# Cross attention: the two key tiles of a head's probabilities are summed on GpSimd, and one product of ones makes each denominator

## The chip, the cores and the metric

The kernel runs on one core of a Trainium2 chip. The metric is the device time of one execution in microseconds; the times below are a median over runs. The engines are called PE (TensorE, products), VectorE (DVE in the profile), ScalarE (ACT), GpSimd (POOL) and SyncE (SP, which issues transfers).

## The reference

A decoder layer over a batch of 16 sequences of 256 tokens, 256 wide, float32: a self attention with its feed forward network (16 heads of 16), a cross attention to a context of the same size with its feed forward network (8 heads of 32), and a mixture of 8 experts that gives each token to the expert with the nearest centroid. What the change touches is the softmax of the cross attention:

```python
scores = jnp.einsum('bqhd,bkhd->bhqk', Q, K) * scale
attn1 = jax.nn.softmax(scores, axis=-1)
attn2 = jax.nn.softmax(scores - 1.0, axis=-1)
lam = jax.nn.sigmoid(lambda_param)
attn = attn1 - lam * attn2
attn_out = jnp.einsum('bhqk,bkhd->bqhd', attn, V).reshape(B, Sq, D_MODEL)
attn_out = attn_out @ Wo
```

The two softmaxes are equal, since a constant shift cancels, so the kernel computes one and multiplies by 1 - lam (in the weights `w1o`). The denominator of a query is the sum of the exponentials over all 256 keys.

## The kernel before

**Stages and turns.** The work on a batch is cut into stages: P loads, A is the self attention with its network, B the cross attention, D its network, C the norms, the rows and the nearest centroid of the result. A turn runs each stage once, each on another batch: A on batch a, B on a-1, D on a-2, C on a-3. `PHASES` (line 138) lists 20 turns: turn 0 has P alone, turn 1 adds A, turn 2 adds B, turn 3 D, and turns 4 to 15 run all of them in a loop; turn 16 has no P, turn 17 (B, D, C) no A, and so on. Behind the turns come the routing and the tiles of the experts. B runs in turns 2 to 17, 16 times.

**Order.** Nothing schedules at run time. Each engine has its instructions in the order in which its function `turn` writes them, and waits on semaphores. For the attention part of a turn all engines follow the list `PLAN` (lines 77 to 81), and take from it what is theirs: a "score" entry is products of PE and exponentials of ScalarE, and for A a multiplication by a bias table on VectorE (line 1358); "weigh" is PE's products of the probabilities with the values; "out" is an eighth of D's last product; "norm" is VectorE's division by the denominators (`normalised`, line 1202). Behind the list, PE goes on to A.wo (output product of the self attention, line 1869), eighth 6 of D's product, B.wo (output product of the cross attention, line 1875), the transposes of A.z, eighth 7, and the network of A.

**PSUM banks.** A job has a fixed bank (`BANK_OF`). `claim` waits until the job that had the bank before has been read, `full` waits for a job's products, `taken` for its reading.

**Cross attention of a batch.** Scores are made transposed, keys on the partitions: a head has two key tiles of 128, each by 256 queries. ScalarE's exponential (line 862) puts a head's two tiles into one of six slots of `b_p` in SBUF. Weigh B n (n = 0, 1; line 1714) serves four heads; each has 32 of PE's columns, so the four products of a group run beside each other. For each key tile there are two groups of four: values times probabilities into the left half of the bank, and a block of ones times probabilities into the right half, which makes the denominators on 32 rows per head. The bank sums over the key tiles. That is four groups, 16 products, per weigh. The signal `b_p_used` says that the slots were read: ScalarE waits for it before heads 6 and 7, SyncE before it loads `w11_low` into the same space, VectorE before it normalises. VectorE's normalisation of B (lines 1220 to 1228) is a transpose of the denominators, a reciprocal, a transpose back and a product; B.wo on PE waits for it with `taken` for B.o0 and B.o1.

**GpSimd** works in its own `turn` (line 1011): low parts for A, then D's residual (lines 1028 to 1034), then line 1039, which waits for A's sums of squares of this turn, and the norms of all stages.

`b_ctxT` and `b_xT` hold the transposed context and input of B; PE reads them early in the turn, for k, v and q, and they are rewritten in the next turn.

Of the kernel before, what the change touches and what calls it, by code (L numbers as in the profile page):

```python
# [27 lines left out]
ALU = mybir.AluOpType  # L28
# [5 lines left out]
T = S // P  # L34
# [34 lines left out]
def a_s(*heads):  # L69
    return ("score", "A", heads)  # L70
# [5 lines left out]

PLAN = [a_s(0, 1), a_s(2, 3), ("lengths", "C", 0), ("out", "D", 0), ("out", "D", 1), ("rows", "C", 0)]
PLAN += [b_s(0, 1, 2, 3), ("weigh", "A", 0), ("distances", "C", 0), ("out", "D", 2), ("expert", "C", 0)]
PLAN += [a_s(4, 5), a_s(6, 7), ("weigh", "B", 0), a_s(8, 9), a_s(10, 11), ("weigh", "A", 1), ("out", "D", 3)]
PLAN += [a_s(12, 13), a_s(14, 15), ("weigh", "A", 2), ("out", "D", 4), b_s(4, 5, 6, 7), ("weigh", "A", 3)]  # L80
PLAN += [("out", "D", 5), ("weigh", "B", 1), ("norm", "A", 0), ("norm", "A", 1), ("norm", "B", 0), ("norm", "B", 1)]

# [91 lines left out]
def _build(nc, d, ctx):  # L174
# [43 lines left out]
    def taken(eng, turn, job, lone=False):  # L218

        wait(eng, bank_free[BANK_OF[job]], turn.used(job) + 1, lone)  # L220
# [196 lines left out]
    def flat(ap):  # L417
# [19 lines left out]
        "a_p_used": H0 // GROUP, "a_rec": 3 * C, "a_ms": T, "a_rz": 2, "a_xy": 1, "a_zhi": 1, "a_hhi": 4,  # L437

        "b_loaded": 16, "b_stats": T, "b_mv": T, "b_norm": 2, "x1_kept": 1, "x1_kept2": 1, "b_xl": T, "b_hi": 2,
        "b_p_used": H1 // GROUP, "b_rec": 3 * C, "b_stats2": T, "b_mv2": T, "b_norm2": 2, "b_q": T, "b_qb2": 2, "d_qhi": 1,  # L440

        "c_stats": T, "c_mv": T, "c_norm": 2, "c_gain": T, "c_x2": T, "c_stats2": T,
        "c_mv2": T, "c_norms": 10, "c_xs": T, "c_rows": 2 * T, "c_stored": 32, "c_nx": T, "c_tmp": T,
# [20 lines left out]

    def tok(t):
        return slice(t * P, (t + 1) * P)

    block = ctx.enter_context(nc.Block())
    ctx.enter_context(nc.allow_non_contiguous_dma(reason="a few vectors laid over partitions, once"))
# [468 lines left out]
    def _(pool):  # L938
# [18 lines left out]
        def mask_bias():  # L957


            for q in range(H0 // GROUP):  # L960
                pool.wait_ge(s_exp, q + 1)
                heads = slice(GROUP * q, GROUP * q + GROUP)
                for at in (P, S):
                    part = eb[:, heads, at:at + P]
                    pool.affine_select(out=part, in_=part, compare_op=ALU.is_gt, fill=0.0, base=0,
                                       pattern=[[0, GROUP], [1, P]], channel_multiplier=-1).then_inc(s_masked, 1)
                pool.wait_ge(s_masked, 3 * q + 2)
                pool.memset(eb[:, heads, P:SCOLS:S], 1.0).then_inc(s_masked, 1)
            pool.wait_ge(s_later, LATER_LOADED)
            pool.tensor_tensor(vecs[:, B1], vecs[:, B1], vecs[:, FB2], ALU.add).then_inc(s_masked, 1)  # L970
            pool.wait_ge(s_masked, 3 * H0 // GROUP + 1)
# [39 lines left out]
        def turn(it):  # L1011
            A, Bb, Dd, Cc = (st in it.stages for st in "ABDC")
            a, b, dd, c = (it.batch(st) for st in "ABDC")
            if A:
                for t in range(T):
                    after(pool, "a_hi", a, 2 * t + 2)
                    hat = a_hat[:, t].rearrange("p (h d) -> p h d", d=D0)
                    for slot in (2, 3):
                        ins = pool.tensor_tensor(a_split[:, t, H0:, slot, :], hat[:, H0:], a_split[:, t, H0:, 0, :],  # L1019
                                                 ALU.subtract)  # L1020
                    ins.then_inc(sig["a_lo_k"], 1)
                if Dd:
                    after(pool, "a_lo_q", a)
            if Dd:
                if Cc:
                    after(pool, "c_stats", c)
                after(pool, "b_q", dd)
                pool.tensor_tensor(d_q[:], b_q[:], over_t(vecs[:, G1]), ALU.mult).then_inc(sig["b_qb2"], 1)
                after(pool, "b_qb2", dd, 1)
                pool.tensor_tensor(d_q[:], d_q[:], over_t(vecs[:, B1]), ALU.add).then_inc(sig["b_qb2"], 1)  # L1030
                if Cc:
                    after(pool, "c_x2", c)
                after(pool, "x1_kept", dd)
                pool.tensor_tensor(x1_keep2[:], x1_keep[:], over_t(vecs[:, B2]), ALU.add).then_inc(sig["x1_kept2"], 1)
            if it.first == 1:
                mask_bias()
            if A:
                after(pool, "a_ms", a)
                pool.tensor_scalar(a_rz[:, 0], a_ms[:], 1.0 / D, 1e-6, ALU.mult, ALU.add).then_inc(sig["a_rz"], 1)  # L1039
                after(pool, "a_rz", a, 1)  # L1040
                power(a_rz[:, 1], a_rz[:, 0], "a_rz")
                after(pool, "a_kept", a)
                pool.tensor_tensor(x_keep[:], x_keep[:], a_xl[:], ALU.add).then_inc(sig["a_xy"], 1)
            if Bb:
                after(pool, "b_mv2", b)
                layer(b_mv2, b_rs2, "b_norm2", b, 1e-5)
            if "P" in it.stages:
                p = it.batch("P")
                after(pool, "a_mv", p)
                layer_then_rms(a_mv, a_sc, "a_norms", p, 1e-5)  # L1050
            if Dd:
                after(pool, "c_mv", dd)
                layer(c_mv, c_rs, "c_norm", dd, 1e-5)
            if A:
                after(pool, "b_mv", a)
                layer(b_mv, b_rs, "b_norm", a, 1e-5)
            if Dd:
                after(pool, "c_mv2", dd)
                layer_then_rms(c_mv2, c_sc, "c_norms", dd, 1e-5)
# [537 lines left out]
    def _(pe):  # L1597
        mm = nc.tensor.matmul

        def product(out, lhsT, rhs, first=True, last=True, **kw):  # L1600
            return mm(out, lhsT=lhsT, rhs=rhs, start=first, stop=last, **kw)  # L1601
# [38 lines left out]
        def rows_out(it, job, xT, w, of_tile=tok):  # L1640

            ps = claim(pe, it, job)
            for t in range(T):
                for c in range(C):
                    ins = product(ps[:, t * D:(t + 1) * D], xT[:, c, of_tile(t)], w[:, c, :], c == 0, c == C - 1)
            ins.then_inc(f_sem(job), 1)
# [52 lines left out]
        def weigh(it, st, n):  # L1699


            if st == "A":
                c_, par = n // 2, n % 2
                job = f"A.o{c_}"
                ps = claim(pe, it, job) if par == 0 else bank[BANK_OF[job]]
                after(pe, "a_p", it.batch("A"), GROUP * (n + 1))
                slot = GROUP * n % NPA
                for kt, cols in ((0, slice(0, S)), (1, slice(S, SCOLS))):
                    at = slice(par * S, par * S + cols.stop - cols.start)
                    for j in range(GROUP):  # L1710
                        ins = product(ps[32 * j:32 * j + 32, at], a_v[:, kt, GROUP * n + j], a_p[:, slot + j, cols],
                                      par == 0 and kt == 0, False, skip_group_check=True, tile_position=(0, 32 * j))
                ins.then_inc(sig["a_p_used"], 1)
            else:
                job = f"B.o{n}"
                ps = claim(pe, it, job)
                taken(pe, it, f"B.s{GROUP * n + GROUP - 1}")
                for kt in range(T):
                    for half in range(2):
                        for j in range(GROUP):  # L1720
                            h = GROUP * n + j
                            lhs = ones[:, 0:D1] if half else b_v[:, kt, h * D1:(h + 1) * D1]
                            ins = product(ps[32 * j:32 * j + 32, half * S:(half + 1) * S], lhs, b_p[:, h % NPB, kt],
                                          kt == 0 and half == 0, False, skip_group_check=True,
                                          tile_position=(0, 32 * j))
                ins.then_inc(sig["b_p_used"], 1)

        def turn(it):
            A, Bb, Dd, Cc = (st in it.stages for st in "ABDC")
# [116 lines left out]
            for what, st, n in plan_of(it):  # L1846
                if st not in it.stages:
                    continue
                if what == "score":
                    if st == "B" and n[0] == 0:  # L1850
                        taken(pe, it, "B.max")
                        taken(pe, it, "B.v")
                        taken(pe, it, "B.k")
                        taken(pe, it, "B.q_")
                    if st == "B":
                        scores_b(it, n)
                    else:
                        scores_a(it, n)
                if what == "weigh":
                    weigh(it, st, n)  # L1860
                if what == "out":
                    out_eighth(n)
                if what == "rows":
                    turn_rows()
                if what == "distances":
                    distances()
            if A:
                after(pe, "a_rec", a)
                rows_out(it, "A.wo", a_yT, w0o, lambda t: tok(T - 1 - t))
            if Dd:  # L1870
                out_eighth(6)
            if Bb:
# [182 lines left out]
```

## Time and profile before

| | before |
|---|---|
| median of 3 runs | 1298.75 us (1298.19 to 1299.41) |
| profiled execution, first to last instruction | 1292.8 us |
| PE, matmuls | 1185.8 us busy, 92% |
| PE, weight loads | 945.4 us, 73% |
| VectorE | 845.0 us, 65% |
| ScalarE | 626.6 us, 48% |
| GpSimd | 417.6 us, 32% |
| one steady turn (turn 10) | 59.09 us |

The profile is of one execution and shows its span; the time of a run is taken around it, and the median lies 6 us above the span. Matmuls are pipelined: the busy time of one contains the fill of the array, so the pace at which they start tells their cost. In the timeline a row merges neighbouring instructions of one kind; a product of 32-bit floats gives two records.

### The profile page before, as it was taken

The numbers are of one execution on the slowest core, as the hardware profiler recorded it, in microseconds if no ns is written. First come the engines' busy times: TensorE is split into PE (matmuls) and PEld (weight loads), VectorE is DVE, ScalarE is ACT, GpSimd is POOL, SyncE is SP. The second block draws the span as 40 slices with busy tenths as digits, with TensorE's granted clock in tenths as the row PEclk, the third lists the DMA queues.
The fourth block names the chain that finished last, engine by engine and source line by source line (L and its number), as shares of the span: only waits on it lengthen the run. The fifth ranks groups of instructions, "written<-read, shape, count | busy, mean of one in ns | idle before, by whom it ended". The sixth has DMA issues, their size and how long they took to land.

```text
span 1292.8 us, 29943 instructions
## 1 busy us (share of the span) xinstructions
PE 1185.8 (92%) x9698; PEld 945.4 (73%) x9699; DVE 845.0 (65%) x2166; ACT 626.6 (48%) x1296; POOL 417.6 (32%) x711
## 2 busy tenths in 40 slices
PE   5487999999999999999999999999999726999998
PEld 3274778787777878787877778787877614888886
DVE  4727668677777777786777777776865664333332
ACT  3427355564647474655646474746553541222222
POOL 2310314142322314141423223141502413555554
PEclk9598999999999999999999999999999856999999
DMA  8502530303030321303030312213037401222221
GB/s 267 142 1 115 228 115 17 116 16 114 16 114 28 102 81 49 128 18 114 16 114 16 114 39 90 86 44 130 9 115 271 169 33 37 73 70 77 68 77 46
DMA packets 51769, 112.30 MB, mean 87 GB/s; under 512 B 7333, under 2 KB 38863, under 8 KB 44944
## 3 DMA queue, kind: packets, MB, share of 16 engines
q1 hardware_dynamic: 45456, 96.81, 22.0%
q0 software_dynamic: 5616, 14.43, 3.8%
q10 hardware_dynamic: 656, 0.52, 0.1%
q8 instruction: 25, 0.41, 0.1%
q14 instruction: 16, 0.13, 0.0%
HBM read 89.72 MB, written 22.94 MB: 87 GB/s over the span
## 4 chain that ended last, share of the span: by engine, by line
PE 75%; DVE 12%; ACT 5%; issue 5%; POOL 1%; DMA 1%; SPq 0%; DVEq 0%; ACTq 0%; POOLq 0%
PE bank L1601 68%; PE bank L1636 3%; DVE a_p L1358 2%; PE bank L1802 2%; ACT shared L862 2%; PE bank L1983 1%; ACT a_p L857 1%; DVE up_low L1168 1%; PE bank L1950 1%; DVE b_ql L1258 1%; DVE a_split L1285 1%; DVE a_split L1286 1%; DVE a_split L1284 1%; DVE a_ss L1295 1%; POOL shared L975 1%
## 5 line engine op out<-in xcount | busy, mean ns | idle before, releaser
L1601 PE MATMUL bank<-shared 128*128 128x256 f32 (+4 forms) x1728 | 319.1, 375 | 25.0 <-DVE shared L1528 12.2
L1601 PEld LDWEIGHTS bank<-shared 128*128 128x128 f32 (+2 forms) x1728 | 220.1, 166 | 85.5 <-issue 31.3
L1358 DVE TENSOR_TENSOR a_p<-a_p,eb 128x385 f32<-128x385 f32 x256 | 125.9, 555 | 74.2 <-ACT a_p L857 74.2
L1039 POOL TENSOR_SCALAR a_rz<-a_ms 128x2 f32<-128x2 f32 x16 | 3.1, 192 | 405.5 <-ACT a_sq L889 405.5
L857 ACT ACTIVATE a_p<-bank 128x385 f32<-128x385 f32 x256 | 105.1, 503 | 42.7 <-PE bank L1601 42.6
L1564 DVE TENSOR_TENSOR shared<-bank,shared 128x512 f32<-128x512 f32 x39 | 27.0, 691 | 94.1 <-ACT shared L924 94.1
L862 ACT ACTIVATE shared<-bank 128x512 f32<-128x512 f32 x128 | 66.1, 602 | 36.1 <-PE bank L1601 36.1
L1321 DVE TENSOR_REDUCE shared<-bank 128x2 f32<-128x512 f32 x128 | 79.4, 682 | 1.2 <-PE bank L1601 1.2
L1019 POOL TENSOR_TENSOR a_split<-a_sq,a_split 128x256 f16<-128x256 f32 x64 | 42.8, 700 | 103.0 <-ACT a_split L807 103.0
L1601 PE MATMUL bank<-down,shared 128*128 x312 | 73.7, 379 | 0.8 <-ACT shared L926 0.8
L1601 PEld LDWEIGHTS bank<-down,shared 128*128 128x128 f32 x312 | 59.0, 189 | 10.0 <-issue 1.0
L1601 PE MATMUL bank<-a_p,a_v 128*32 128x256 f32 (+1 forms) x1024 | 58.5, 347 | 7.9 <-DVE a_p L1358 6.2
L924 ACT ACTIVATE shared<-bank 128x512 f32<-128x512 f32 x39 | 23.3, 597 | 85.1 <-PE bank L1601 85.1
L1601 PE MATMUL bank<-w_low,a_hT_hi 128*128 128x256 f32 x224 | 62.9, 281 | 0.0
L1601 PE MATMUL bank<-w_hi,a_hT_low 128*128 128x256 f32 x224 | 62.6, 279 | 0.0
L1601 PE MATMUL bank<-w_hi,a_hT_hi 128*128 128x256 f32 x224 | 62.5, 279 | 0.0
L1091 POOL DMA_INDIRECT out_rows<-shared x39 | 39.5, 1013 | 70.6 <-DVE shared L1574 62.9
L975 POOL TENSOR_TENSOR shared<-shared,mhalf 128x2 f32<-128x2 f32 x80 | 58.1, 726 | 12.7 <-POOL shared L1007 6.6
L1601 PE MATMUL bank<-w0qk,a_xnT 128*128 128x512 f32 x128 | 60.0, 612 | 0.7 <-ACT a_xnT L750 0.7
L1601 PE MATMUL bank<-d_qT_hi,w_hi 128*128 128x256 f32 x256 | 58.1, 309 | 1.8 <-DVE d_qT_low L1179 1.8
L895 ACT ACTIVATE a_hT_hi<-bank 128x512 fp32r<-128x512 f32 x56 | 33.6, 599 | 52.8 <-PE bank L1601 52.8
L1601 PE MATMUL bank<-up_hi,m_xhi 128*128 x156 | 53.0, 421 | 0.3 <-issue 0.3
(251 smaller groups left out, 2928.9 us busy)
## 6 DMA issues: line engine op xcount, KB each, us to landing
w_low<-low_w SPq DMA_DIRECT2D x44, 1024.0 KB, 4.8
up<-in_L_ffn_up_w SPq DMA_DIRECT2D x8, 1024.0 KB, 14.4
x_in<-in_x SPq DMA_DIRECT2D x16, 256.0 KB, 2.7
shared<-in_ctx SPq DMA_DIRECT2D x16, 256.0 KB, 3.0
rows_x<-shared SPq DMA_DIRECT2D x16, 256.0 KB, 5.9
rows_skip<-shared SPq DMA_DIRECT2D x16, 256.0 KB, 6.2
down<-in_L_ffn_down_w SPq DMA_DIRECT2D x8, 512.0 KB, 12.4
toep<-a_hT SPq DMA_DIRECT2D x1, 3072.0 KB, 10.2
```

What stands on the lines that cost most here:

```text
L857: nc.scalar.activation(a_p[:, head % NPA], ps[:, 0:SCOLS], ACT.Exp).then_inc(e_sem(f"A.s{head}"), 1)
L862: nc.scalar.activation(b_p[:, head % NPB].rearrange("p t s -> p (t s)"), ps[:], ACT.Exp).then_inc(e_sem(f"B.s{head}"), 1)
L895: nc.scalar.activation(flat(a_hT_hi[:, 2 * n:2 * n + 2]), ps[:], ACT.Relu).then_inc(sig["a_hhi"], 1)
L975: pool.tensor_tensor(out, in_, mhalf[:, 0:out.shape[-1]], ALU.pow).then_inc(sig[name], 1)
L1019: ins = pool.tensor_tensor(a_split[:, t, H0:, slot, :], hat[:, H0:], a_split[:, t, H0:, 0, :], ALU.subtract)
L1091: pool.indirect_dma_start(out=d["out"], out_offset=bass.IndirectOffsetOnAxis(ap=m_token[:, u], axis=0), in_=m_out[:, u], in_offset=None, b ...
L1321: dve.tensor_reduce(b_nm[:, n // 4, :, n % 4, 0:1], ps[:].rearrange("p (m s) -> p m s", s=S), AX_X, ALU.max, negate=True).then_inc(e_sem(f ...
L1358: tt(a_p[:, n_ % NPA], a_p[:, n_ % NPA], eb[:, n_], ALU.mult).then_inc(sig["a_p"], 1)
L1564: tt(m_h[:, u], bank[2 + 2 * u][:], m_sg[:, u], ALU.mult).then_inc(mig[u]["m_h"], 1)
L1601: return mm(out, lhsT=lhsT, rhs=rhs, start=first, stop=last, **kw)
L1636: ins = nc.tensor.transpose(ps[:, c * S + t * P:c * S + (t + 1) * P], x[:, t, c * P:(c + 1) * P], ident[:])
L1802: ins = nc.tensor.transpose(ps[:, g * P:(g + 1) * P], a_split[:, t, h:h + 2].rearrange("p h s d -> p (h s d)"), ident16[:])
```

## The change

A head's two key tiles are added on GpSimd (`tensor_tensor`, 128x256), head by head, into a quarter of `b_ctxT` or `b_xT`, which are free by then. PE multiplies the ones by this sum: one group of four products for each n in place of two. The group is no longer part of weigh B n but a job of its own, `denominators_b`: for n = 0 a new entry "ones" in `PLAN` behind weigh A 1, for n = 1 behind A.wo. Each of its four products waits for the sum of its head (`b_sum`). `b_p_used` is signalled behind these products instead of at the end of weigh B. The adds stand in GpSimd's queue behind line 1034 and ahead of line 1039; those of heads 4 to 7 wait until the first denominators are made, since they write over the sums of heads 0 to 3.

```diff
-PLAN += [a_s(4, 5), a_s(6, 7), ("weigh", "B", 0), a_s(8, 9), a_s(10, 11), ("weigh", "A", 1), ("out", "D", 3)]
+PLAN += [a_s(4, 5), a_s(6, 7), ("weigh", "B", 0), a_s(8, 9), a_s(10, 11), ("weigh", "A", 1), ("ones", "B", 0), ("out", "D", 3)]
...
+    def summed(eng, batch, n, j):
+
+        after(eng, "b_sum", batch, GROUP * n + j + 1)
+
+    def key_sum(j):
+
+        return (b_ctxT, b_xT)[j // 2][:, j % 2]
...
+            if Bb:
+                for h in range(H1):
+                    taken(pool, it, f"B.s{h}")
+                    if h == GROUP:
+                        after(pool, "b_p_used", b, 1)
+                    pool.tensor_tensor(key_sum(h % GROUP), b_p[:, h % NPB, 0], b_p[:, h % NPB, 1], ALU.add
+                                       ).then_inc(sig["b_sum"], 1)
...
                 for kt in range(T):
-                    for half in range(2):
-                        for j in range(GROUP):
-                            h = GROUP * n + j
-                            lhs = ones[:, 0:D1] if half else b_v[:, kt, h * D1:(h + 1) * D1]
-                            ins = product(ps[32 * j:32 * j + 32, half * S:(half + 1) * S], lhs, b_p[:, h % NPB, kt],
-                                          kt == 0 and half == 0, False, skip_group_check=True,
-                                          tile_position=(0, 32 * j))
-                ins.then_inc(sig["b_p_used"], 1)
+                    for j in range(GROUP):
+                        h = GROUP * n + j
+                        product(ps[32 * j:32 * j + 32, 0:S], b_v[:, kt, h * D1:(h + 1) * D1], b_p[:, h % NPB, kt],
+                                kt == 0, False, skip_group_check=True, tile_position=(0, 32 * j))
+
+        def denominators_b(it, n):
+
+            ps = bank[BANK_OF[f"B.o{n}"]]
+            for j in range(GROUP):
+                summed(pe, it.batch("B"), n, j)
+                ins = product(ps[32 * j:32 * j + 32, S:2 * S], ones[:, 0:D1], key_sum(j), False, False,
+                              skip_group_check=True, tile_position=(0, 32 * j))
+            ins.then_inc(sig["b_p_used"], 1)
...
             if A:
                 after(pe, "a_rec", a)
                 rows_out(it, "A.wo", a_yT, w0o, lambda t: tok(T - 1 - t))
+            if Bb:
+                denominators_b(it, 1)
             if Dd:
                 out_eighth(6)
```

## Rows read from the trace of the kernel before

**Rows 1.** The page, chain that ended last: share of the span by engine.
```profile
PE 75%; DVE 12%; ACT 5%; issue 5%; POOL 1%; DMA 1%; SPq 0%; DVEq 0%; ACTq 0%; POOLq 0%
```
**Rows 2.** Windows, turn 10: length, then busy us per engine (PE, PEld, DVE, ACT, POOL), PE clock, DMA.
```profile
561.62:620.71 59.09, 58.61 (x543) 46.59 (x541) 45.21 (x117) 33.42 (x73) 17.46 (x35) 1.00 0.20 71
```
**Rows 3.** Timeline of PE, turn 10: start, busy us, engine, line, operation, out and in.
```profile
590.40 0.61 PE L1601 MATMUL bank<-shared,ones 128*32 128x256 f32 x8
590.83 0.61 PE L1601 MATMUL bank<-shared 128*32 128x256 f32 x8
...
592.43 0.86 PE L1601 MATMUL bank<-a_p,a_v 128*32 128x256 f32 x16
593.22 1.13 PE L1601 MATMUL bank<-shared 128*128 128x256 f32 x4
594.29 0.51 PE L1601 MATMUL bank<-a_qk 64*128 64x256 f16 x8
```
**Rows 4.** Timeline of VectorE, turn 10: bias multiplications of heads 4-7 and 12-15.
```profile
590.40 1.97 DVE L1358 TENSOR_TENSOR a_p<-a_p,eb 128x385 f32<-128x385 f32 x4 [0.41 <-ACT a_p L857]
...
595.26 1.97 DVE L1358 TENSOR_TENSOR a_p<-a_p,eb 128x385 f32<-128x385 f32 x4 [0.51 <-ACT a_p L857]
```
**Rows 5.** Timeline of ScalarE, turn 10: exponentials of cross attention's heads 0-3 and 4-7.
```profile
586.85 2.06 ACT L862 ACTIVATE shared<-bank 128x512 f32<-128x512 f32 x4 [0.26 <-PE bank L1601]
...
597.92 2.06 ACT L862 ACTIVATE shared<-bank 128x512 f32<-128x512 f32 x4 [1.54 <-PE bank L1601]
```
**Rows 6.** Timeline of PE, turn 10: weigh B 1, A.wo, eighth 6 with B.wo, A.z.
```profile
600.04 0.64 PE L1601 MATMUL bank<-shared 128*32 128x256 f32 x8 [0.29 <-ACT shared L862]
...
601.90 1.99 PE L1601 MATMUL bank<-w0o,a_yT 128*128 128x256 f32 x8
603.73 2.75 PE L1601 MATMUL bank<-shared 128*128 128x256 f32 x12
606.32 0.60 PE L1636 MATMUL bank<-ident,a_xl 128*128 128x128 f32 x4
```
**Rows 7.** Timeline of VectorE, turn 10: end of A's normalisation, last step of B.o1.
```profile
600.01 0.42 DVE L1214 TENSOR_TENSOR shared<-shared 128x256 f32<-128x256 f32 x1
600.47 0.45 DVE L1218 STREAM_TRANSPOSE a_yT<-shared 128x256 f32<-128x256 f32 x1
...
603.53 0.42 DVE L1228 TENSOR_TENSOR shared<-bank,shared 128x256 f32<-128x256 f32 x1
```
**Rows 8.** Timeline of PE, turn 17 (no stage A): weigh B 1's last group to B.wo.
```profile
1006.02 0.64 PE L1601 MATMUL bank<-shared,ones 128*32 128x256 f32 x8
1006.59 1.13 PE L1601 MATMUL bank<-shared 128*128 128x256 f32 x4
1008.45 2.83 PE L1601 MATMUL bank<-shared 128*128 128x256 f32 x12 [0.72 <-issue]
```
**Rows 9.** GpSimd: two groups (busy us, mean ns, idle before), one timeline row of turn 10.
```profile
L1028 POOL TENSOR_TENSOR shared<-shared 128x512 f32<-128x512 f32 x16 | 20.7, 1294 | 47.4 <-DVE a_split L1338 47.4
...
L970 POOL TENSOR_TENSOR shared<-shared 128x256 f32<-128x256 f32 x1 | 0.7, 724 | 4.8 <-DMA shared<-in_L_ffn_scale 4.8
...
608.54 0.19 POOL L1039 TENSOR_SCALAR a_rz<-a_ms 128x2 f32<-128x2 f32 x1 [25.40 <-ACT a_sq L889]
```
**Rows 10.** Timeline of turn 1: GpSimd and VectorE beside each other.
```profile
30.61 4.43 POOL L1019 TENSOR_TENSOR a_split<-a_sq,a_split 128x256 f16<-128x256 f32 x4 [13.28 <-ACT a_split L807]
...
32.94 1.57 DVE L1153 TENSOR_TENSOR eb<-eb,shared 128x1024 f32<-128x1024 f32 x1
...
35.62 1.22 DVE L1153 TENSOR_TENSOR eb<-eb,shared 128x1024 f32<-128x1024 f32 x1
```
**Rows 11.** Timeline of PE, start of turn 18: two idle times, and what ran behind.
```profile
1014.07 0.66 PE L1636 MATMUL bank<-ident,shared 128*128 128x128 f32 x4 [2.79 <-DVE shared L1199]
1016.56 0.76 PE L1601 MATMUL bank<-d_qT_hi,w_hi 128*128 128x256 f32 x2 [1.83 <-DVE d_qT_low L1179]
...
1021.81 0.53 PE L1601 MATMUL bank<-d_qT_hi,w_hi 128*128 128x256 f32 x2
```

More of the change, by code:

```diff
@@ L439, in _build @@
         "b_loaded": 16, "b_stats": T, "b_mv": T, "b_norm": 2, "x1_kept": 1, "x1_kept2": 1, "b_xl": T, "b_hi": 2,
-        "b_p_used": H1 // GROUP, "b_rec": 3 * C, "b_stats2": T, "b_mv2": T, "b_norm2": 2, "b_q": T, "b_qb2": 2, "d_qhi": 1,
+        "b_p_used": H1 // GROUP, "b_sum": H1, "b_rec": 3 * C, "b_stats2": T, "b_mv2": T, "b_norm2": 2, "b_q": T, "b_qb2": 2, "d_qhi": 1,
         "c_stats": T, "c_mv": T, "c_norm": 2, "c_gain": T, "c_x2": T, "c_stats2": T,
@@ L1860, in turn @@
                     weigh(it, st, n)
+                if what == "ones":
+                    denominators_b(it, n)
                 if what == "out":
```

## Prediction

> **What bounds the kernel now.** I read the chain of work that ended last first: three quarters of the span hang on PE [rows 1]. Then the busy time by stretch, over one turn of the loop: PE is busy 58.61 of 59.09 us, and the granted clock is 1.00, so the steady turn is a queue of PE instructions with almost no hole [rows 2]. So the question is, instruction by instruction, where PE's queue would stand after the edit. For that I read the timeline of PE through the two "weigh B" jobs of turn 10, and the same stretch on VectorE and ScalarE. The durations of matmuls are a trap here: a group of four products (eight records) of ones is shown as 0.61 us, but matmuls overlap. What counts is the pace: the next group starts 0.43 us after it, 590.40 to 590.83 [rows 3].
>
> **Part 1, what is removed.** Each batch loses two of its four groups of ones, 2 x 0.43 = 0.86 us of PE's queue, over 16 batches 13.8 us. That is the most that the edit can give; if all of it reached the end the time would be 1285.
>
> **Part 2, the first half of a turn.** The group taken out of weigh B 0 stands ahead of weigh A 1, and so does the one that is moved behind it. Weigh A 1 starts at 592.43 [rows 3]. VectorE's four multiplications of heads 4 to 7 run from 590.40 for 1.97 us, to 592.37 [rows 4]: weigh A 1 starts 0.06 us after them, so PE waits for VectorE there. Those multiplications hang on scores that PE issued before weigh B 0, so nothing that is cut out of weigh B 0 makes them earlier. Both groups (0.86 us) turn into wait: gain 0. But the group that is kept is now put behind the wait, between weigh A 1 and the next eighth of D.out (593.22), and costs its 0.43 us there: the scores of heads 12 to 15 go from 594.29 to 594.72 [rows 3]. VectorE's last four multiplications follow those scores by 0.97 us (595.26) and go with them, to 595.69 [rows 4]; so do cross attention's second scores, their exponentials (597.92 to 598.35) [rows 5] and weigh B 1 (600.04 to 600.47) [rows 6]. First half: +0.43 us a turn.
>
> **Part 3, the second half.** Weigh B 1 is now two groups: 600.47 + 0.86 = 601.33, where PE could go on to A.wo, against 601.90 before [rows 6]. But A.wo needs VectorE's normalisation of A, whose last step ran 600.47 + 0.45 = 600.92 before [rows 7] and is moved by 0.43 to 601.35. So A.wo starts at about 601.41, unless the adds on GpSimd slow VectorE (part 4). A.wo holds PE 603.73 - 601.90 = 1.83 us [rows 6]; then come the second denominators, at 603.24.
>
> What is behind them decides. VectorE's normalisation of B.o1 waits for the denominators, and B.wo waits for it. Before, four groups and A.wo and an eighth of D.out lay in PE's queue between: VectorE was done with B.o1 at 603.53 + 0.42 = 603.95 [rows 7], and PE reached B.wo at 603.73 + 4/12 of 2.75 = 604.65 [rows 6], 0.7 us later. After, only the eighth of D.out (0.92 us) covers it. The trace shows this very case once, in turn 17, which has no stage A: last group of weigh B 1 at 1006.02, eighth of D.out at 1006.59, B.wo only at 1008.45 after an idle of 0.72 [rows 8]. From the start of the last group to B.wo that is 2.43 us. So B.wo starts at 603.24 + 2.43 = 605.67 instead of 604.65: **+1.02 us a turn**. Behind VectorE's new wait its residual add for A.wo is queued (0.69 us); the transposes of A.z, which need it, come 606.32 - 604.65 = 1.67 us after B.wo [rows 6], so it is hidden. What follows on all engines hangs on B.wo and A.z and moves with them; I see no hole on PE behind them that could take the shift back (0.48 us of idle in the whole turn [rows 2]).
>
> **Part 4, the adds on GpSimd.** Eight a batch. An add of 128x256 took 724 ns on GpSimd, the only one of that size; with twice the columns 1294 ns, half of which is 647 [rows 9]. I take 0.65, as sixteen rows stand behind it. GpSimd is idle 25.4 us ahead of L1039 in this stretch [rows 9], and all that it does later waits for work after A.wo. Sums 0 to 3 follow the exponentials that began at 586.85 and ended at 588.91 [rows 5]: the first can start at about 587.5, four take 2.6, done at 590.1, and are wanted at 593.22. Sums 4 to 7 start at about 598.35 + 0.6 + 0.1 = 599.05, done at 601.65, wanted at 603.24. Even at the slowest price in the trace, four in 4.43 us [rows 10], they end at 591.9 and 603.5, about when they are wanted. So the adds cost PE nothing by being late.
>
> They can cost by being beside VectorE. In the setup, GpSimd's four subtractions of 128x256 took 4.43 us while VectorE worked on operands from SBUF, and VectorE's L1153 took 1.57 us beside them, against 1.22 where it began with GpSimd idle [rows 10]. So a VectorE instruction that meets GpSimd there loses some 0.35 us. In the new place sums 4 to 7 fill 599.05 to 601.65, and VectorE's L1214 of A.o1, which reads two operands from SBUF and began at 600.01 [rows 7], now comes at 600.44, in the middle of them; it lies on the path to A.wo. The loss lies between 0 (the two don't meet) and one add, 0.65; I take the 0.35 of the row: **+1.37 us a turn**. Sums 0 to 3 end 0.3 us before VectorE's L1358 at 590.40, so they are taken at nothing; if that cover is gone, weigh A 1 is late by up to one add (0.65).
>
> The Trainium skill, "SBUF — State Buffer", section "Who interferes with whom", states a rule that speaks against the adds: VectorE's second read interface is GpSimd's only one, a VectorE instruction with two SBUF inputs shares it with a GpSimd instruction that reads SBUF, and whoever is first holds it to its end. By it L1214 would wait for the rest of the third add, 600.35 + 0.65 - 600.44 = 0.56 us, which makes +1.58 a turn and 1322. The trace agrees in kind, with 0.35, and the sum goes by that.
>
> **Other moved things.** The load of w11's low part waits on SyncE for the last denominators and goes about 2 us later; the two row stores of stage C queue behind it. The load is wanted in the next turn's D.h0, and VectorE's wait for the stores stands far down its queue, behind all of D's output: nothing; if that cover failed it would show as a wait of PE at D.h0, and cost up to those 2 us a turn. ScalarE's exponentials of heads 6 and 7 wait for the first denominators (593.65) and come at 599: nothing.
>
> **Sum.** Turns 3 to 16 are of this kind; turn 2 lacks D, and I count it the same: 15 x 1.37 = 20.6. In turn 17 no stage A stands between: one group of the first half counts in full (-0.43), and in the second the last sum ends about 1.3 us after the last exponential (four adds of 0.65 against exponentials 0.49 apart), which leaves -0.1: -0.5. Together +20.1. The profiled execution has a span of 1292.8, 6 us under the median of the runs; I take those 6 as unchanged: 1298.75 + 20.1 = 1319.
>
> **Rivals.**
> - *VectorE is not held up by the adds.* L1214 was 424 ns in the trace of before, where it never met GpSimd; if it finds a gap, the turn gains only 1.02: 15 x 1.02 - 0.5 = 14.8, 1313.5. Chance 0.22.
> - *PE's queue is all that counts (the other side).* One mechanism: other engines keep ahead of PE, so that its waits at weigh A 1 and B.wo stay as they are and the shorter queue arrives in full: 13.8 us less, 1285. For it speaks that PE is busy 99% of the turn. It decides at B.wo: it would have to start at 603.8, and if its start is past 604.65 the turn is slower. Against it speak 592.37 to 592.43, and turn 17. Chance 0.05.
> - *The added waits only eat the gain.* If part 2 costs nothing (weigh A 1 no longer held by VectorE, 0.43 less) and the wait at B.wo is half covered, a turn is within 0.1 us: 1297 to 1301. Chance 0.05.
> - *The clock falls in the new wait.* At the start of turn 18 PE idled 2.79 us and then 1.83 us, and the products behind took 0.76 for two [rows 11]: they ran at the lower level, 1.2 GHz. The new wait at B.wo is 1 us; the 0.72 us in turn 17 was not followed by slower products (2.83 us for twelve, against 2.75) [rows 6, 8]. It was back at about 1021.8, some 7.7 us later [rows 11]; once a turn, half of that would be lost: 15 x 3.8 on top, about 1376. Chance 0.04.
> - *The sums aren't ready*, since GpSimd shares its time or its port worse than any row shows: a wait at either denominators, 0.65 us a turn for each add that is late, 1329 for one. Chance 0.06.
>
> **How the numbers follow.** The likeliest case, VectorE held up by between 0.2 and 0.65 us, has 0.58 and gives 15 x 1.22 - 0.5 = 17.8 to 15 x 1.67 - 0.5 = 24.6, so 1316 to 1324. With the rival at 1313.5 and what I may have misread by 0.1 us a turn (the change of tiling between products, the added waits), the range is 1309 to 1326. A measurement of this kernel can tell about 0.2% (2.6 us) from no change. Faster 0.05, same 0.05, slower 0.90.
>
> **What would show it.** In the profile after: a steady turn of about 60.5 us instead of 59.09; weigh A 1 still starting right behind VectorE's L1358, with a longer idle of PE; the first denominators between it and the eighth of D.out; PE idle about 1 us ahead of B.wo, released by VectorE's last step of B.o1; L1214 of A.o1 longer than 0.43. I am wrong if B.wo starts without a wait, if weigh A 1 comes earlier in the turn, or if PE stands idle at the denominators themselves.

## The result, and the profile after

| | before | after |
|---|---|---|
| median of 4 runs each | 1299.08 us | 1317.47 us (1313.29 to 1318.86) |
| ratio | | 1.0147, 95% interval 1.0126 to 1.0168 |
| profiled execution, span | 1292.8 us | 1316.0 us |
| steady turn (loop) | 59.09 us | 60.33 us |
| records of products of ones for cross attention | 512 | 256 |

The kernel is 1.5% slower; half of the products of ones are gone, and every turn of the loop is 1.24 us longer. The windows view over one turn, from one B.wo to the next (columns as in [rows 2]):

```profile
560.43:620.76 60.33, 58.51 (x524) 45.76 (x525) 45.59 (x117) 33.29 (x72) 23.21 (x43) 1.00 0.21 69
```

The clock is 1.00 as before. PE has fewer instructions, yet its busy time is all but the same: the records of matmuls overlap, so busy time is not a count of the work. What grew is the time in which it has none running, 1.82 us against 0.48. GpSimd's 5.8 us more are the adds. Where PE stands is seen in its timeline; this is turn 10 from the scores of heads 4 to 7 to the transposes of A.z. The whole turn lies 15.03 us later than in the trace of before (604.53 here, 589.50 there), so 15.03 is taken off below to compare.

```profile
604.53 0.51 PE L1616 MATMUL bank<-a_qk 64*128 64x256 f16 x8
604.97 1.07 PE L1616 MATMUL bank<-shared 128*32 128x256 f32 x16
605.97 0.34 PE L1616 MATMUL bank<-a_qk 64*128 64x256 f16 x4
606.60 0.34 PE L1616 MATMUL bank<-a_qk 64*128 64x256 f16 x4 [0.29 <-ACT a_p L865]
607.46 0.86 PE L1616 MATMUL bank<-a_p,a_v 128*32 128x256 f32 x16 [0.52 <-DVE a_p L1373]
608.13 0.62 PE L1616 MATMUL bank<-shared,ones 128*32 128x256 f32 x8
608.68 1.13 PE L1616 MATMUL bank<-shared 128*128 128x256 f32 x4
609.75 0.51 PE L1616 MATMUL bank<-a_qk 64*128 64x256 f16 x8
...
615.41 1.07 PE L1616 MATMUL bank<-shared 128*32 128x256 f32 x16 [0.29 <-ACT shared L870]
616.45 1.99 PE L1616 MATMUL bank<-w0o,a_yT 128*128 128x256 f32 x8
618.37 0.64 PE L1616 MATMUL bank<-shared,ones 128*32 128x256 f32 x8
618.94 1.13 PE L1616 MATMUL bank<-shared 128*128 128x256 f32 x4
620.76 2.00 PE L1616 MATMUL bank<-shared 128*128 128x256 f32 x8 [0.69 <-DVE shared L1243]
622.59 0.60 PE L1651 MATMUL bank<-ident,a_xl 128*128 128x128 f32 x4
```

Weigh B 0 (604.97) is two groups shorter, and weigh A 1 comes at 607.46 - 15.03 = 592.43, to the hundredth where it was [rows 3]: PE now idles 0.52 us for VectorE. The first denominators behind it push the scores of heads 12 to 15 from 594.29 to 594.72. A.wo starts at 601.42, earlier than the 601.90 of [rows 6], and B.wo at 605.73, with a wait for VectorE's last step of B.o1 that was not there before. VectorE's timeline around A.wo and B.wo, and GpSimd's second adds (line 1050):

```profile
615.47 0.45 DVE L1229 TENSOR_TENSOR shared<-shared 128x256 f32<-128x256 f32 x1
615.95 0.45 DVE L1233 STREAM_TRANSPOSE a_yT<-shared 128x256 f32<-128x256 f32 x1
...
619.08 0.45 DVE L1237 STREAM_TRANSPOSE shared<-bank 128x256 f32<-128x256 f32 x1 [1.18 <-PE bank L1616]
...
620.28 0.42 DVE L1243 TENSOR_TENSOR shared<-bank,shared 128x256 f32<-128x256 f32 x1
```
```profile
614.23 2.97 POOL L1050 TENSOR_TENSOR shared<-shared 128x256 f32<-128x256 f32 x4 [8.79 <-ACT shared L870]
```

VectorE idles 1.18 us for the denominators, does its four steps, and PE starts B.wo right behind them (620.28 + 0.42 = 620.70). This is the pattern of turn 17 in [rows 8], now in each turn. The adds end at 617.20, 1.2 us before their products.

The two profiled spans differ by 23.2 us, the medians by 18.4. The part that is not in the turns of the loop is seen in the starts of A.wo: in turn 1, which has no stage B, it is 0.68 us later already (62.75 against 62.07), in turn 2 it is 3.72 (131.85, 128.13), in turn 3 5.77 (194.04, 188.27), and from there 1.24 a turn. Most of the 5.77 seems not to come from the change: `adds_only` below, which is as fast as the kernel before, has A.wo of turn 3 4.32 us later than this trace of before, and `before_reordered`, which makes no sums at all, 4.01. So some 4 us belong to the one execution of before that was profiled. It was a quick one: its span lies 6 us under the median of the runs, while the profiled run of the changed kernel took only 1.8 us more than its span (1317.79, 1316.0). The medians' 18.4 is the better measure of the change.

### The profile page after: what moved, and what is told of

The parts are those of the page before. It is cut to its first block, busy times and chain, and to the rows that moved or that the text cites. A ratio compares the mean times of both kernels' runs of the same rounds, so it can differ in the third digit from the quotient of the medians.

```text
span 1316.0 us, 29863 instructions
## 1 busy us (share of the span) xinstructions
PE 1186.1 (90%) x9442; PEld 934.5 (71%) x9443; DVE 851.7 (65%) x2166; ACT 624.7 (47%) x1296; POOL 510.1 (39%) x839
## 4 chain that ended last, share of the span: by engine, by line
PE 76%; DVE 12%; issue 4%; ACT 4%; POOL 1%; DMA 1%; SPq 0%; ACTq 0%; DVEq 0%; POOLq 0%
PE bank L1616 68%; PE bank L1651 3%; DVE a_p L1373 3%; PE bank L1822 2%; ACT shared L870 1%; PE bank L2007 1%; ACT a_p L865 1%; DVE up_low L1183 1%; PE bank L1974 1%; POOL shared L983 1%; PE bank L1834 0%; DVE b_ql L1273 0%; DVE shared L1237 0%; DVE shared L1241 0%; DVE shared L1243 0%
## 5 line engine op out<-in xcount | busy, mean ns | idle before, releaser
L1050 POOL TENSOR_TENSOR shared<-shared 128x256 f32<-128x256 f32 x128 | 92.6, 755 | 219.4 <-ACT shared L870 219.4
```

The costliest lines, as they stand in the source:

```text
L1050: pool.tensor_tensor(key_sum(h % GROUP), b_p[:, h % NPB, 0], b_p[:, h % NPB, 1], ALU.add).then_inc(sig["b_sum"], 1)
```

## The experiments

Each run is compared with the kernel before by the ratio of times, and by the length of a turn of the loop, the distance of the starts of A.wo in neighbouring turns (within one run these differ by up to 0.1 us).

| run | turn of the loop, us | median, us | ratio to before (95%) |
|---|---|---|---|
| before | 59.09 | | 1 |
| after | 60.33 | 1317.47 | 1.0147 (1.0126 to 1.0168) |
| adds_only | 59.09 | 1299.75 | 0.9999 (0.9981 to 1.0016) |
| first_half_only | 59.49 | 1303.34 | 1.0048 (1.0032 to 1.0064) |
| second_half_only | 60.19 | 1316.87 | 1.0132 (1.0099 to 1.0165) |
| ones0_early | 59.93 | 1313.01 | 1.0118 (1.0072 to 1.0164) |
| both_early | 59.53 | 1302.43 | 1.0036 (1.0022 to 1.0050) |
| reordered | 58.54 | 1290.95 | 0.9948 (0.9928 to 0.9968) |
| filled | 58.66 | 1291.65 | 0.9944 (0.9925 to 0.9964) |
| before_reordered | 59.10 | 1299.03 | 1.0012 (0.9996 to 1.0027) |
| adds_later_64 | 60.64 | 1320.48 | 1.0170 (1.0133 to 1.0208) |
| adds_later_384 | 60.30 | 1316.82 | 1.0145 (1.0103 to 1.0187) |

**The adds alone.**

```diff
 the changed kernel, but
-    two groups of values in weigh B, denominators_b(it, 0) and denominators_b(it, 1)
+    four groups in weigh B as before; PE waits for b_sum only ahead of B.wo
+    ScalarE and SyncE wait for b_sum before they write over b_p
```

> The eight adds on GpSimd are made, but PE keeps its four groups per weigh B and nobody on PE's path uses the sums. Theory (the loss comes from two waits of PE on VectorE, not from the adds): a steady turn stays at 59.1 us; only in the turns outside the loop (2, 3, 16), where A's normalisation product on VectorE took 0.84 to 0.96 us in the changed kernel, some 0.5 us each may show, so within 2 us of the kernel before. Rival (VectorE held up by the adds): if its loss of 0.35 to 0.5 us in the normalisation of A reached the end in each turn, A.wo would start 0 to 0.4 us later and the time would rise by up to 15 x 0.4 = 6 us.

The turn is 59.09 us and the ratio 0.9999: the adds cost nothing. Yet VectorE was held up. Its product of A.o1 took 0.70 us beside the adds, where [rows 7] have 0.42:

```profile
603.46 2.98 POOL L1054 TENSOR_TENSOR shared<-shared 128x256 f32<-128x256 f32 x4 [8.54 <-ACT shared L873]
...
604.45 0.70 DVE L1233 TENSOR_TENSOR shared<-shared 128x256 f32<-128x256 f32 x1
```

With four groups in weigh B 1, PE comes to A.wo later than VectorE all the same, and the loss is covered.

**One half at a time.**

```diff
 both: ScalarE and SyncE wait for b_sum before they write over b_p
 first_half_only: weigh B 1 keeps four groups; PE waits for b_sum ahead of B.wo
-                denominators_b(it, 1)
 second_half_only: weigh B 0 keeps four groups; GpSimd's adds of heads 4 to 7 wait for those of 0 to 3
-("weigh", "A", 1), ("ones", "B", 0), ("out", "D", 3)]
+("weigh", "A", 1), ("out", "D", 3)]
```

> Only the first denominators are made from the sums (behind weigh A 1); weigh B 1 keeps its four groups, so VectorE's normalisation of B.o1 has its old cover. Theory: the removed group ahead of weigh A 1 gives nothing, the group behind it costs 0.43 to 0.5 us, so a steady turn is 59.5 to 59.6 us and the time rises by some 6 us (about 1305), with no wait ahead of B.wo. Rival (a removed group is a gain wherever it stands): a turn of 58.66 us, 6.9 us less than before, 1292.

> Only the second denominators are made from the sums (behind A.wo); weigh B 0 keeps its four groups and the entry behind weigh A 1 is gone. Theory: A.wo starts when VectorE has finished A.o1, about 0.9 us earlier than in the kernel before, and B.wo 1.92 + 2.39 us after that: 0.8 us later than before, so a steady turn is 59.9 us, with PE idle about 0.7 us ahead of B.wo; 15 x 0.8 = 12 us more, about 1311. Rival (PE's queue decides): 0.43 us a turn less, 1292.

The first half alone costs 0.40 us a turn, close to the 0.43 to 0.5 that were expected: a shorter queue ahead of a wait is no gain, and a group behind it is a loss. The second half alone costs 1.10 instead of 0.8. Its timeline shows the missing part: B.wo waits as expected, but A.wo too is late.

```profile
617.76 0.69 DVE L1233 TENSOR_TENSOR shared<-shared 128x256 f32<-128x256 f32 x1
...
618.99 1.99 PE L1620 MATMUL bank<-w0o,a_yT 128*128 128x256 f32 x8
620.91 0.64 PE L1620 MATMUL bank<-shared,ones 128*32 128x256 f32 x8
621.48 1.13 PE L1620 MATMUL bank<-shared 128*128 128x256 f32 x4
```

VectorE's product took 0.69 us, 0.27 more than alone, and here A.wo hangs on it; 0.8 + 0.27 is about the 1.10. In the changed kernel the same product took 0.45.

**The denominators at another place.**

```diff
 ones0_early
-a_s(10, 11), ("weigh", "A", 1), ("ones", "B", 0), ("out", "D", 3)]
+a_s(10, 11), ("ones", "B", 0), ("weigh", "A", 1), ("out", "D", 3)]
 both_early: this, and
+            if Bb:
+                denominators_b(it, 1)
             if A:
                 after(pe, "a_rec", a)
                 rows_out(it, "A.wo", a_yT, w0o, lambda t: tok(T - 1 - t))
-            if Bb:
-                denominators_b(it, 1)
```

> The changed kernel with one entry of the list moved: the first denominators stand ahead of weigh A 1, in PE's wait for VectorE, instead of behind it. Theory: they cost nothing there, since weigh A 1 is held by VectorE anyway, so 0.43 us a turn is given back: a steady turn of 59.9 us, about 1311, as with the second half alone. Rival (the sums are not ready that early, or the place in the queue does not matter): weigh A 1 comes later than before, and the turn stays at 60.3 us or grows, 1317 or more.

> The changed kernel with both denominators moved ahead: the first in front of weigh A 1, the second in front of A.wo, where VectorE's normalisation of B.o1 has A.wo and the eighth of D.out as its cover again. Theory: the wait ahead of B.wo is gone; in its place PE waits for the last sum in front of the second denominators (four adds of 0.73 us behind the exponentials), so A.wo starts some 0.2 us later than in the kernel before and the turn is 59.2 to 59.4 us, about 1302. Rival (the wait ahead of B.wo is not VectorE's cover but something else that the sums bring): PE still waits ahead of B.wo and the turn stays at 59.9 us, 1311.

Ahead of weigh A 1 the first denominators cost nothing: 60.33 - 59.93 = 0.40 us back. With the second ones ahead of A.wo the wait at B.wo is gone, and the turn is 59.53; the expected 59.2 to 59.4 was somewhat low. The timeline of both_early:

```profile
605.80 1.07 PE L1616 MATMUL bank<-shared 128*32 128x256 f32 x16 [0.30 <-ACT shared L870]
606.68 1.58 PE L1616 MATMUL bank<-shared,ones 128*32 128x256 f32 x8
608.19 1.99 PE L1616 MATMUL bank<-w0o,a_yT 128*128 128x256 f32 x8
610.02 2.75 PE L1616 MATMUL bank<-shared 128*128 128x256 f32 x12
```
```profile
604.62 2.97 POOL L1050 TENSOR_TENSOR shared<-shared 128x256 f32<-128x256 f32 x4 [8.38 <-ACT shared L870]
```

The eight records of ones take 1.58 us instead of 0.62, since the products wait for their sums: GpSimd's four adds end at 604.62 + 2.97 = 607.59, and the last product starts at 607.64. So A.wo comes 608.19 - 605.80 = 2.39 us after weigh B 1, against 1.86 in [rows 6]. Eighth 6 and B.wo follow without a hole (2.75 for twelve).

**Covering both waits.**

```diff
 reordered: ones0_early, and on PE
             if Bb:
                 denominators_b(it, 1)
             if Dd:
                 out_eighth(6)
-            if Bb:
-                taken(pe, it, "B.o0")
-                taken(pe, it, "B.o1")
-                rows_out(it, "B.wo", b_yT, w1o)
             if A:
                 taken(pe, it, "A.wo")
                 transposes(it, "A.z", a_xl)
             if Dd:
                 out_eighth(7)
+            if Bb:
+                taken(pe, it, "B.o0")
+                taken(pe, it, "B.o1")
+                rows_out(it, "B.wo", b_yT, w1o)
 on VectorE: A.wo's addition ahead of normalised(it, "B", 1, b_yT),
             the low part of A.z ahead of B.wo's addition
 filled: reordered, and
-("ones", "B", 0), ("weigh", "A", 1), ("out", "D", 3)]
+("ones", "B", 0), ("out", "D", 3), ("weigh", "A", 1)]
 before_reordered: the kernel before, with the same order on PE and VectorE
```

> The first denominators in front of weigh A 1, and B.wo with VectorE's normalisation of B.o1 moved back: on PE the transposes of A.z and the last eighth of D.out go ahead of B.wo, on VectorE A.wo's addition goes ahead of the normalisation of B.o1 and the low part of A.z ahead of B.wo's addition. Theory: both waits on VectorE are covered, so the turn is 59.93 us less the 1.06 us of wait ahead of B.wo, and less up to 0.28 us behind A.z: 58.6 to 58.9 us, 1291 to 1295, faster than the kernel before. Rival (the wait only moves, to A.z, which needs A.wo's addition): a turn of 59.1 us or more, 1299 or more.

> The reordered kernel, and the eighth of D.out that stood behind weigh A 1 goes ahead of it as well, into what is left of PE's wait for VectorE there. Theory (the group taken out of weigh B 0 became wait, so it can be had by filling that wait): some 0.5 us less a turn than the reordered kernel, 58.1 to 58.3 us, about 1286. Rival (weigh A 1 is now the late one and holds up VectorE's later work): no gain over the reordered kernel.

> The kernel before (four groups per weigh, no adds on GpSimd) with the same reordering of B.wo, A.z and the normalisation of B.o1, as a control. Theory: there PE does not wait ahead of B.wo, so the reordering alone gives only the idle behind A.z, at most 0.28 us a turn: 58.8 to 59.1 us, 1294 to 1299. Rival (the reordering is the gain, and the sums do nothing in it): it is as fast as the reordered kernel with the sums or faster.

Reordered is faster than the kernel before, by 0.5% (0.9928 to 0.9968), and the control with the old products and the new order is not (0.9996 to 1.0027). So the shorter queue of PE is worth something, once what waits for VectorE has other work ahead of it. PE's timeline from A.wo on has no wait for B.o1:

```profile
601.44 1.99 PE L1618 MATMUL bank<-w0o,a_yT 128*128 128x256 f32 x8
603.36 0.64 PE L1618 MATMUL bank<-shared,ones 128*32 128x256 f32 x8
603.93 1.13 PE L1618 MATMUL bank<-shared 128*128 128x256 f32 x4
604.90 0.60 PE L1653 MATMUL bank<-ident,a_xl 128*128 128x128 f32 x4
605.34 2.76 PE L1618 MATMUL bank<-shared 128*128 128x256 f32 x12
```

Filled was expected to gain 0.5 us more and gained nothing (58.66). My error: the wait ahead of weigh A 1 was all but full already. In reordered the ones stand there, and weigh A 1 starts 2.93 us after the scores of heads 4 to 7 (592.87 and 589.94), the same 2.93 as in the other kernels, with an idle of 0.29 us ahead of the scores of heads 10 and 11, for ScalarE, and none behind. An eighth of D.out of 1.06 us put there makes weigh A 1 late by as much as it gives behind: in filled it starts 4.12 us after those scores (594.16, 590.04). The rival recorded for this run was right.

```profile
589.94 0.51 PE L1618 MATMUL bank<-a_qk 64*128 64x256 f16 x8
...
592.01 0.34 PE L1618 MATMUL bank<-a_qk 64*128 64x256 f16 x4 [0.29 <-ACT a_p L865]
592.28 0.79 PE L1618 MATMUL bank<-shared,ones 128*32 128x256 f32 x8
592.87 0.86 PE L1618 MATMUL bank<-a_p,a_v 128*32 128x256 f32 x16
```

**When an add meets VectorE.**

```diff
                     if h == GROUP:
                         after(pool, "b_p_used", b, 1)
+                        pool.memset(pad[:], 0.0).then_inc(sig["b_pad"], 1)
+                        after(pool, "b_pad", b, 1)
```

`pad` is a tile of its own, 64 or 384 columns wide.

> The changed kernel with one memset of 128x64 on GpSimd ahead of the add of head 4, which delays the four adds by about 0.33 us. Theory (an add holds up a VectorE product with two operands from SBUF until it lets go, and the adds let go 0.54, 1.27 and 2.0 us after the first began): A's normalisation product of A.o1, which came 1.24 us after the adds began and lost 0.03, now comes 0.91 after and loses 0.36, so A.wo is 0.33 us later and the loop's turn is 60.66 us, 4 us more in all. Rival (adds and VectorE do not hold each other up, the long products in turns 2, 3 and 16 have another cause): the product stays at 0.42 to 0.45 us and the turn at 60.33.

> The same with a memset of 128x384, a delay of about 0.6 us. Theory: the product comes 0.65 us after the adds began, just after the first let go, and loses 0.62 us, so the loop's turn is 60.92 us, 7 us more than the changed kernel. Rival: 60.33 us as there.

```profile
621.23 2.97 POOL L1053 TENSOR_TENSOR shared<-shared 128x256 f32<-128x256 f32 x4 [0.18 <-POOL pad L1051]
...
622.16 0.77 DVE L1232 TENSOR_TENSOR shared<-shared 128x256 f32<-128x256 f32 x1
```
```profile
614.30 3.04 POOL L1053 TENSOR_TENSOR shared<-shared 128x256 f32<-128x256 f32 x4 [0.18 <-POOL pad L1051]
...
614.96 0.42 DVE L1232 TENSOR_TENSOR shared<-shared 128x256 f32<-128x256 f32 x1
```

The first fence is of the 64 columns: the product comes 0.93 us after the adds began, takes 0.77, and the turn is 60.64, as expected (60.66). The second is of the 384 columns: it comes 0.66 us after they began and is not held up at all, against the expected 0.62, and the turn is 60.30. So the hold is real and depends on the moment, but my picture of it, a lock without a gap between two adds, was wrong: 0.66 us after the start VectorE gets in between the first and the second add, and GpSimd pays, since that second add takes 0.99 us where an undisturbed one takes 0.73.

## Why the prediction was right or wrong, point by point

**The step that failed is the hold-up of VectorE by the adds**, "+0.35", which made 1.37 a turn out of 1.02. In the loop of the changed kernel L1214 (now L1229) took 0.45 us, so the term is 0.03. I had its place nearly right (forecast 600.44 - 599.05 = 1.39 us after the adds began, measured 1.24), but whether it costs 0 or 0.5 is a matter of a tenth of a microsecond, and the experiments gave 0 (adds_later_384), 0.03 (after), 0.27 (second_half_only), 0.28 (adds_only) and 0.35 (adds_later_64) for the same instruction. Outside the loop the term was there: in turn 3 of the changed kernel

```profile
191.12 2.97 POOL L1050 TENSOR_TENSOR shared<-shared 128x256 f32<-128x256 f32 x4 [7.92 <-ACT shared L870]
...
192.55 0.96 DVE L1229 TENSOR_TENSOR shared<-shared 128x256 f32<-128x256 f32 x1
```

the product lost 0.54 us; it took 0.84 us in turn 2 and 0.95 in turn 16. The rule of the Trainium skill, "SBUF — State Buffer", section "Who interferes with whom", that the first of the two holds the interface to its end, agrees with these in kind. The 1.58 us a turn that I worked out by it does not hold in the loop. Even with the measured phase the product would have lost 0.17 by it, as the second add is shown until 1.41 us after the first began and the product came at 1.24; 0.03 was measured.

**What stood in its place.** With that term at 0.03, A.wo was forecast at 601.44 and came at 601.42. Three smaller sizes make up the 1.24. From A.wo to the second denominators it was 1.92 us, not 1.83, as it also is in second_half_only and reordered; I put this down to the change of tiling that I had left to the range, which no run shows by itself. From there to B.wo 2.39, not 2.43 as in turn 17. And I had B.wo of the kernel before at 604.65, by the mean pace of a merged row; B.wo takes 622.59 - 620.76 = 1.83 us to A.z, so it was at 606.32 - 1.83 = 604.49, 0.16 earlier than I had read. 605.73 - 604.49 = 1.24.

**The first half: right.** Forecast +0.43, measured 0.40 alone (first_half_only) and 0.40 given back (ones0_early). Weigh A 1 did not move by a hundredth.

**The wait at B.wo: right in its place and its cause.** PE's wait there is released by VectorE's last step of B.o1; it goes when the denominators go ahead of A.wo (both_early) or other work goes ahead of B.wo (reordered). The forecast without the adds' term, 1.02, and the 0.2 of the sizes above give it.

**The adds' own time: mis-sized, without effect in the loop.** I took 0.65 an add; the median was 0.73, the single row of 724 ns in [rows 9] was the better one. The second sums still came 1.2 us before their products. The cover of the first ones was as thin as feared, as the fourth add ends at 605.43: VectorE's cast ahead of its multiplications of heads 4 to 7, which I had not looked at, was held up, and used up the idle of 0.41 us that [rows 4] show in front of them.

```profile
604.85 0.61 DVE L1268 CAST expert_of<-shared 128x2 uint32 x1
605.43 3.85 DVE L1373 TENSOR_TENSOR a_p<-a_p,eb 128x385 f32<-128x385 f32 x8
```

In the kernel before the same cast took 0.17:

```profile
589.82 0.17 DVE L1253 CAST expert_of<-shared 128x2 uint32 x1
```

The multiplications start 0.90 us after the scores (605.43, 604.53), as before (590.40, 589.50), now with no idle left.

**Turn 17: forecast -0.5, measured 0.** VectorE's addition behind B.wo is 24.21 us later than before in turn 16 and 24.21 in turn 17. The group that was to be saved in the first half was not: the first denominators' eight records took 1.07 us there instead of 0.64, as they stand right behind weigh B 0 and the last add ended 0.40 us after the first product had begun (1022.98, 1022.58).

**The total.** The forecast 1319 and the measured 1317.47 are near each other in part by luck. The forecast's own case, 15 x 1.37 - 0.5, is 20.1 us, and 15 x 1.24 - 0.5 is 18.1: the hold-up that was missing in the loop, 0.32 a turn, was largely made up by three small sizes that I had not forecast, some 0.2 together. The -0.5 of turn 17 was not there either, against which turns 3 and 16, with the hold-up, cost 1.86 and 1.59 (by VectorE's addition behind B.wo). What fits the loop is the rival in which VectorE is not held up, with larger small terms. The rival on the other side, that PE's queue is all that counts, needed B.wo at 603.8; it came at 605.73. Reordered shows what it takes to make it true in part, with 0.55 us a turn. The rival that the waits only eat the gain fails in the first half, which cost 0.40. The clock stayed at 1.00 over the wait, and in the loop no sum was late.

## What to carry to other kernels

Work that is removed ahead of a wait for another engine only makes that wait longer. So look for the next such wait behind the place, and ask which other engine's work the removed instructions had covered. When a product is moved behind another job, its consumer's latency moves too, and needs new work ahead of whoever waits for it; here an order with such work made a slower kernel one that is 0.5% faster than the first. A tenth of a microsecond decides whether two engines that share an interface meet, so such a term belongs in the range and not in the sum, unless a row of the same phase shows it.

## What the runs showed of the hardware that was not expected

- The hold between GpSimd's adds and a VectorE product with two operands from SBUF follows the rhythm of the adds. Measured from the start of the first add, the product lost 0 when it came after 0.66 us, 0.35 after 0.93, 0.27 after 1.00 (second_half_only), 0.03 after 1.24, 0 after 1.32 (second_half_only, turn 16) and 0.54 after 1.43 (turn 3). An undisturbed add is shown as 0.73 us, but the adds start 0.69 apart, and the held products ended at just two moments, 1.69 to 1.70 and 2.39 us after the first add began, 0.69 apart too. Behind a held product the next add takes 0.90 to 0.93 us.
- VectorE's cast of 128x2 took 0.61 us beside the adds and 0.17 alone, though it reads one operand. The Trainium skill, "SBUF — State Buffer", section "Who interferes with whom", counts casts, under conditions on their operands, among the operations that can take the interfaces shared with GpSimd, and this trace agrees.
